# The turned attention outputs take PSUM banks 4 and 5 instead of 6 and 7

### What does this kernel compute?

```python
def _L0_xattn_ref(q, k, v, mask, wq_w, ...):
    ...
    attn = jax.nn.softmax(attn, axis=-1)
    out = jnp.einsum('bhst,bhtd->bhsd', attn, wv)
    out = out.transpose(0, 2, 1, 3).reshape(B, S, D)
    return lin(out, out_w, out_b)
...
x = x + _L0_xattn_ref(_layernorm(x), ctx_1024, ctx_1024, mask, ...)
x = x + _L0_ffn_ref(_layernorm(x), ...)
x = x + _L1_xattn_ref(_layernorm(x), ctx_1024, ctx_1024)
...
```

### What does the change do?

The ring for "o" becomes that of "p". The two kinds then take banks 4 and 5 by turns from one common counter.

```diff
 ACC = [6, 7]
 SCORE_RING = [0, 1, 2, 3]
 PROB_RING = [4, 5]
-UNIT_RING = {"s": SCORE_RING, "p": PROB_RING, "o": ACC}
+UNIT_RING = {"s": SCORE_RING, "p": PROB_RING, "o": PROB_RING}
```

### What does the profiler show before the change?

The page is one execution under the profiler, slowest core; times in us unless marked ns, Lnnn a source line. Parts: engine busy times, 40 slices in busy tenths (PEclk is TensorE's granted clock), DMA queues, the critical chain, the costliest instruction groups (busy, mean ns, idle before and its releaser), DMA issues.

```text
span 1563.4 us, 25715 instructions
## 1 busy us (share of the span) xinstructions
PE 1287.2 (82%) x8174; PEld 1056.7 (68%) x8186; DVE 829.2 (53%) x2347; ACT 448.3 (29%) x1130; POOL 289.4 (19%) x307
## 2 busy tenths in 40 slices
PE   5887397397469897999977877787789999999996
PEld 3554264354357676888855656565689999999996
DVE  2349868868876775222256757576742222222221
ACT  2736236137122332111223233323221111111111
POOL 2010021030010002000224354442431111111111
PEclk9988678788579998999989989989899999999999
DMA  9998041050175476888501011010678888888884
GB/s 341 354 258 187 1 143 69 0 184 27 46 252 200 148 272 232 297 296 299 172 4 37 14 38 44 28 41 1 233 275 300 309 318 318 306 326 310 310 324 143
DMA packets 116319, 291.53 MB, mean 186 GB/s; under 512 B 8192, under 2 KB 90528, under 8 KB 101024
## 3 DMA queue, kind: packets, MB, share of 16 engines
q1 hardware_dynamic: 106032, 273.00, 50.3%
q0 software_dynamic: 10224, 17.77, 4.5%
HBM read 218.84 MB, written 71.90 MB: 186 GB/s over the span
## 4 chain that ended last, share of the span: by engine, by line
PE 48%; issue 20%; DVE 15%; POOL 6%; DMA 6%; ACT 3%; SPq 1%; DVEq 0%; POOLq 0%; ACTq 0%
PE bank L847 45%; DMA work<-in_moe 4%; DVE work L2539 3%; POOL expert_rows_in L2922 2%; DVE stats L1802 2%; ACT work L1481 1%; DVE x_stream L2539 1%; POOL rstd L2887 1%; DVE row_max L1858 1%; PE bank L1153 1%; DVE extra L2039 1%; POOL rstd L2894 1%; PE bank L854 1%; DVE x_stream L2524 1%; DVE work L1796 1%
## 5 line engine op out<-in xcount | busy, mean ns | idle before, releaser
L847 PE MATMUL bank<-norm_cols,work 128*128 128x128 f32 x3424 | 424.3, 278 | 22.1 <-DMA work<-in_moe 14.0
L847 PEld LDWEIGHTS bank<-norm_cols,work 128*128 128x128 f32 x3424 | 413.8, 194 | 37.7 <-issue 24.0
L1796 DVE TENSOR_TENSOR extra<-bank,span 128x256 f32<-128x256 f32 x202 | 85.3, 425 | 377.9 <-ACT span L1580 377.9
L847 PE MATMUL bank<-work,extra 128*128 128x256 f32 x808 | 207.8, 381 | 0.0
L1580 ACT ACTIVATE span<-bank 128x256 f32<-128x256 f32 x202 | 77.6, 384 | 435.1 <-PE bank L847 435.1
L847 PEld LDWEIGHTS bank<-work,extra 128*128 128x128 f32 x808 | 138.9, 191 | 10.8
L3077 POOL DMA_INDIRECT out_x<-att_rows,slot_token x39 | 60.7, 1557 | 341.7 <-ACT att_rows L1590 295.7
L847 PE MATMUL bank<-norm_cols,weights 128*128 128x128 f32 (+2 forms) x480 | 99.5, 367 | 18.0 <-ACT norm_cols L1621 11.7
L2887 POOL TENSOR_TENSOR rstd<-var_eps,neg_half 128x4 f32<-128x4 f32 x18 | 18.3, 1019 | 484.7 <-DVE var_eps L1808 484.7
L847 PEld LDWEIGHTS bank<-norm_cols,weights 128*128 128x128 f32 x480 | 76.3, 217 | 35.5 <-ACT norm_cols L1621 16.8
L847 PE MATMUL bank<-weights,norm_cols 128*128 128x512 f32 (+1 forms) x192 | 82.5, 574 | 8.3 <-ACT norm_cols L1621 5.5
(11 more groups left out here) (362 smaller groups left out, 1997.7 us busy)
## 6 DMA issues: line engine op xcount, KB each, us to landing
work<-in_moe SPq DMA_DIRECT2D x38, 2048.0 KB, 8.0
work<-in_moe SPq DMA_DIRECT2D x70, 1024.0 KB, 9.2
expert_rows_in<-zero SPq DMA_DIRECT2D x3, 5590.0 KB, 54.1
expert_rows_in<-zero SPq DMA_DIRECT2D x3, 5504.0 KB, 36.5
expert_rows_out<-zero SPq DMA_DIRECT2D x3, 5504.0 KB, 22.6
work<-in_moe SPq DMA_DIRECT2D x31, 512.0 KB, 5.9
weights<-in_moe SPq DMA_DIRECT2D x8, 1024.0 KB, 5.6
att_cols<-expert_rows_in SPq DMA_DIRECT2D x39, 130.0 KB
```

Source lines behind the costliest of these rows:

```text
L847: return pe.matmul(o, l, r, start=a, stop=z)
L1796: return dve.tensor_tensor(o, a, b, op)
```

### What were the times without the change?

| | |
|---|---|
| time, median of 3 runs | 1568.65 us (1565.12 to 1572.03) |
| span of the profiled execution | 1563.4 us |
| TensorE (PE) busy | 1287.2 us (82%) |
| VectorE (DVE) busy | 829.2 us (53%) |
| ScalarE (ACT) busy | 448.3 us (29%) |
| granted TensorE clock, mean | 0.905 |
| attention of the third group, 239 to 284 us: PE, DVE, ACT busy | 32.40, 39.94, 29.92 us of 45 |

### Did it help?

Run time went up by 1.6%.

The kernel after the change took 1593.98 us (median of 4 runs, 1588.75 to 1598.43) beside 1570.34 us before: a ratio of 1.0158, interval 1.0127 to 1.0191. A second set of runs gave 1591.87 us (6 runs) beside 1569.18 us: 1.0151 (1.0127 to 1.0175). It is some 24 us slower.

A forecast was written before the change was run, and what follows sets the result against it. It took the attention to be bound by an in-order relay of TensorE, VectorE and ScalarE with little slack. Four groups at 2.3 to 2.6 us give about 9.5; 1568.65 + 9.5 = 1578.2 us, range 1572.5 to 1584.

The forecast's parts named there:

- the waits that it named: First-stage attention: each "o" waits for ScalarE to copy probabilities from its bank; later probabilities wait for VectorE to read "o".
- The sum: Four attention groups at 2.3 to 2.6 us each, about 9.5 us, added to 1568.65 us.
- The relief: Banks 6 and 7: "oT" no longer waits for "o"; said to end no wait shown, counted as zero.
- the scores are queued behind the wait of o 0: TensorE, third group: scores of unit 6 follow o 0 on the same queue, so VectorE's maxima slip.
- the start of o 0: TensorE, third group: o 0 waits for the first half of ScalarE's copies, 264.96 us, 1.7 us later.
- The first knock-on: VectorE's maxima of unit 6, third group: slip from 265.65 to about 267.2 us, losing 1.5 us.
- some us more: Upward case: longer TensorE gaps could lower its granted clock in the stretch behind; size given only as some us.
- the second half of p 6 waits until VectorE has read o 1: Third group, after o 1: half of the next transposes end at 278.1 instead of 275.9 us, 2.2 us later.
- one group stood for four: First-stage attention: the third group's loss of 2.3 to 2.6 us taken for all four, about 9.5 us.

### Why the prediction had the direction right and the size wrong

The prediction said: slower by 9.5 us, 1578.2 us, range 1572.5 to 1584, with 0.66 on slower by over 0.5%. Measured: 1593.98 us, 1.0158 times the kernel before, some 24 us slower. The direction held, and so did the waits that it named. The sum was under half of what came, because it priced the work behind the waits at the full clock.

In what follows "s", "p", "o" and "oT" are the scores, the turned probabilities, the outputs turned back to rows and the products that these are turned from. The first added wait of a group stands at o 0. What the four groups take from the scores of unit 5 on, the last scores before o 0, grew from 95.08 to 115.26 us (112.78 in a second profile).

**The main cause: waits that the shared ring puts into TensorE's in-order queue, and the lower clock behind them.** An "o" now takes the bank of a "p" that ScalarE has yet to copy, and a later "p" the bank of an "o" that VectorE has yet to read. With the old banks and all of these waits put in by hand the kernel took 1591.03 us (1.0145), beside 1591.87 us for the changed one (1.0151). No effect of the banks as such is seen. The relief, that "oT" no longer waits for "o", was counted as zero; the kernel with the old banks keeps those older waits and still takes the same time, so zero fits.

**Right: the scores are queued behind the wait of o 0.** The prediction put the start of o 0 at 1.7 us later; counted from the group's start, the trace has it 1.8 us later (25.69 against 23.87). The first knock-on, VectorE's maxima of unit 6, was put at 1.5 us and is 2.5. With the scores of unit 6 moved ahead of o 0, banks unchanged, the ratio fell from 1.0151 to 1.0045, so this place in the order carries the larger part of the loss. With o 0 alone moved to the ring of "p" the kernel took 1579.66 us (1.0068).

**Wrong, the step that failed: the matmuls behind the waits were costed at the full clock.** The prediction sized each step behind o 0 from the kernel before, where the stretch from o 0 to o 1 of the third group has a granted clock of 1.00, and named a lower clock only as "some us more" beside the sum. After the change TensorE stood still for 1.81 us ahead of o 0, and the stretch behind it had a clock of 0.61, much of it at the 1.2 GHz level. It grew from 8.94 to 13.04 us. The scores of unit 6 and the transposes of p 4 feed VectorE's maxima and ScalarE's exponentials, so the half-speed matmuls held up the other two engines: VectorE waited 1.61 us for its maxima of unit 6 and 0.97 for those of unit 7, where the kernel before has no gap. What the clock costs was measured by filling the waits with twelve extra transposes each, with every wait still in place: the same stretch then ran at 1.00 in 11.29 us, and the time was 1583.96 us (1.0066). From the scores of unit 5 on, that kernel took 103.01 us. So of the 20.2 us that the changed kernel lost there, 12.3 went with the lower clock (9.8 of 17.7 by the second profile), and the waits alone left 7.9, under the 9.5 that was forecast for all. These are single executions, and the clock of the four groups wasn't quite what it had been before the change (0.88, 0.86, 0.89 and 0.89 against 0.95, 0.82, 0.88 and 0.83), so the split is good to a few us.

The Trainium skill says in "TensorE: Matmul & The Clock Gate", section "What's actually happening", that "the default state is throttled, and activity releases the throttle". The trace agrees, 0.61 behind the idle wait and 1.00 where it was filled.

**The same miss at o 1.** The prediction counted that the second half of p 6 waits until VectorE has read o 1, and put its end 2.2 us later; it came 4.6 us later (41.07 against 36.50 from the group's start). This wait is only 0.3 to 0.4 us in the third group, but the transposes of p 7 behind it took 1.97 us and not 1.09. With the waits of o 0 and o 1 alone the kernel took 1585.14 us (1.0082), and the transposes of p 7 took 1.09 us; with the lesser waits added it took 1591.03 us (1.0145). From the start of o 1 to that of o 2 the four groups took 16.20 us in the first and 21.74 in the second, 5.5 of the 7.4 us by which their profiles differ from the scores of unit 5 on. The other 1.9 us aren't placed.

**No miss: one group stood for four.** The sum took 2.3 to 2.6 us from the third group and multiplied by four; its own steps give 2.2, a small slip. The four groups lost 7.2, 4.3, 5.8 and 4.4 us, so the third is near their mean of 5.4, and the size was missed within each group. Of the first group's 7.2 us, 1.6 lie ahead of any added wait.

**Outside the stretch.** The spans of the two profiles differ by 28.1 us, of which attention is 21.7. The rest of the program, which the change doesn't touch, took 1389.0 us in the profile before and 1395.4 in the one after; in the profiles of the other kernels it was 1383.9 to 1397.0. The remaining 6.4 us are inside that spread and are put down to no cause.

### What carries over to other kernels?

Before an item joins another ring of buffers, look at who empties the buffer that it inherits and at what stands behind it on the same in-order queue: the slip was 1.8 us at o 0 and 5.9 us at the reading of o 2, because the scores feed the other engines and ran at the lower clock. If it has to wait, put first the work that others wait for; here one swap in the order took back some 16 of 24 us. When a wait falls on TensorE in a stretch that runs at the full clock, cost the matmuls behind it at both clock levels; even a wait of 0.3 to 0.4 us had slow transposes behind it. When two profiles are compared, split the stretch at the first place that the change can reach: here the part ahead of it took 80.87 us in one profile of the changed kernel and 84.36 in another.

### What did the runs show of the hardware?

Extra work made a kernel faster: 96 more transposes on TensorE took the changed kernel from 1.015 to 1.0066. The length of a gap by itself didn't decide on the clock. Before the change an idle time of 1.90 us ahead of p 6 (at 274.76) was followed by transposes at the full clock, 1.14 us for eight; after it, 1.81 us ahead of o 0 was followed by eight that took 1.97 us. In the kernel before with only the waits of o 0 and o 1 added, 1.79 us ahead of o 0 in the second group was followed by eight in 1.09 us.
